# An FFN stage with its transposes on the DMA queue and its output made by VectorE alone

### What is the reference?

```python
def act_quant(x):
    scale = 127.0 / jnp.clip(jnp.max(jnp.abs(x), axis=-1, keepdims=True), EPS)
    return jnp.clip(jnp.round(x * scale), -128.0, 127.0) / scale

def weight_quant(w):
    scale = 1.0 / jnp.clip(jnp.mean(jnp.abs(w)), EPS)
    return jnp.clip(jnp.round(w * scale), -1.0, 1.0) / scale

def bitlinear(x, w):
    return jnp.einsum('bsd,hd->bsh', act_quant(x), weight_quant(w))
...
x = x + attention(layernorm(x), ctx)      # 16 heads of 128; rms norms of q and k; image and text keys apart
n = layernorm(x)
x = x + bitlinear(silu(bitlinear(n, w1)) * bitlinear(n, w3), w2)
```

### Which lines change?

The FFN is written anew: its loops are unrolled; both activation transposes are DMA transposes; x, the hidden rows and the outputs have two buffers and transposed x four; x is prepared three tiles ahead; the clamps are left out (as |x| times 127 over its maximum stays within the clamped range); the hidden maximum is one reduction of 1408 columns; the hidden rows are scaled and rounded by ScalarE; one VectorE operation scales the down product from PSUM and adds the residual. Its preparation begins 8 slots earlier in the last attention core, and the load of the first x tiles moves there. All inverse roots are made by VectorE, from a bit shift, a reciprocal and three Newton steps. The transpose and the store of a ternary weight are issued somewhat later in each head part. The diff, cut:

```diff
+            def turn_x(t):
+                sp.wait_ge(s_fxq, t + 1)
+                wait(sp, s_gu, 3 * (t - 3))
+                sp.dma_start_transpose(f_xqt[:, t % 4, :].rearrange("p (m r) -> p m r", r=P), f_xq[:, t % 2, :])\
+                  .then_inc(s_fxt[t % 4], 16)
+
+            def turn_hidden(t):
+                sp.wait_ge(s_hq, t + 1)
+                wait(sp, s_y, t - 1)
+                sp.dma_start_transpose(f_hqt[t % 2].rearrange("p (m r) -> p m r", r=P), f_hq[t % 2])\
+                  .then_inc(s_ht[t % 2], 16)
+
...
+            for t in range(TILES + 4):
+                if inside(t + FFN_AHEAD):
+                    turn_x(t + FFN_AHEAD)
+                if inside(t - 1):
+                    turn_hidden(t - 1)
+                if inside(t - 2):
+                    store_out(t - 2)
+            for r in range(2):
+                sp.wait_ge(s_fout[r], 16 * (TILES // 2))
 
...
             def x_quant(t):
 
-                rwait(pool, s_fa, (t + 1) * FA_PER)
-                rwait(pool, s_fxq, t + CR1)
-                pool.tensor_scalar(f_xr, f_x, fhs[:, 0:1], MAGIC, ALU.mult, ALU.add).then_inc(s_fxr, 1)
-                rwait(pool, s_fxr, t * 2 + 1 + CR1)
-                pool.tensor_scalar(f_xr, f_xr, MAGIC + 127.0, MAGIC - 128.0, ALU.min, ALU.max).then_inc(s_fxr, 1)
-                rwait(pool, s_fxr, t * 2 + 2 + CR1)
-                rwait(pool, s_fxe, t + CR1)
-                pool.tensor_scalar(f_xq, f_xr, MAGIC, None, ALU.subtract).then_inc(s_fxq, 1)
-
-            def final(t):
-
-                rwait(pool, s_fyr, t + 1 + CR1)
-                rwait(pool, s_fout, 16 * t + CR1)
-                pool.tensor_tensor(f_y, f_d, xrow(t), ALU.add).then_inc(s_fy, 1)
-
-            def body(t):
-                if inside(t - 3):
-                    final(t - 3)
-                if inside(t + 2):
-                    x_quant(t + 2)
-
-            x_quant(0)
-            x_quant(1)
-            ffn_tiles(pool, body)
+                pool.wait_ge(s_fxs, t + 1)
+                pool.tensor_scalar(f_x[:, t % 2, :], f_x[:, t % 2, :], fxs[:, 2, t:t + 1], MAGIC, ALU.mult, ALU.add)\
+                    .then_inc(s_fxr, 1)
+                pool.wait_ge(s_fxr, t + 1)
+                if t >= 2:
+                    pool.wait_ge(s_fxt[(t - 2) % 4], 16 * ((t - 2) // 4 + 1))
+                pool.tensor_scalar(f_xq[:, t % 2, :], f_x[:, t % 2, :], MAGIC, None, ALU.subtract).then_inc(s_fxq, 1)
+
+            for t in range(FFN_AHEAD):
+                x_quant(t)
+            for t in range(TILES + 4):
+                if inside(t + FFN_AHEAD):
+                    x_quant(t + FFN_AHEAD)
 
...
+            def hidden_round(t):
+
+                act.wait_ge(s_hs, t + 1)
+                wait(act, s_hq, t)
+                act.activation(f_h2, f_h[t % 2], ACT.Identity, scale=fhm[:, 2, t:t + 1], bias=magic[:, 0:1])\
+                   .then_inc(s_hr, 1)
+
+            def hidden_whole(t):
+
+                act.wait_ge(s_hr, t + 1)
+                if t >= 2:
+                    act.wait_ge(s_ht[t % 2], 16 * (t // 2))
+                act.activation(f_hq[t % 2], f_h2, ACT.Identity, bias=unmagic[:, 0:1]).then_inc(s_hq, 1)
+
+            act.activation(csc[:, 0:1], tiny[:, :], ACT.Square).then_inc(s_warm, 1)
...
-            def body(t):
-                if inside(t - 3):
-                    down_scaled(t - 3)
-                if inside(t - 2):
-                    h_evac(t - 2)
+            for t in range(TILES + 4):
                 if inside(t):
                     silu(t, 0)
                 if inside(t - 1):
-                    h_quant(t - 1)
+                    hidden_round(t - 1)
                 if inside(t):
                     silu(t, 1)
+                if inside(t - 1):
+                    hidden_whole(t - 1)
+                if inside(t):
                     silu(t, 2)
-                if inside(t + 1):
-                    x_evac(t + 1)
-                if t_is(t, 0):
-                    ffn_root(1)
-                    act.wait_ge(s_xall[0], 16)
-                if t_is(t, 1):
-                    act.wait_ge(s_lnf, 2 * LNF_STEPS)
-                    act.wait_ge(s_xall[1], 16)
-                    act.wait_ge(s_xall[2], 16)
-                if inside(t + 3):
-                    x_norm(t + 3)
-
-            x_evac(0)
-            ffn_tiles(act, body)
+                if inside(t + FFN_AHEAD + 1):
+                    x_norm(t + FFN_AHEAD + 1)
 
...
+            def inverse_root(y, x, r, w):
+
+                step(dve.tensor_scalar(r.bitcast(U32), x.bitcast(U32), 1, None, ALU.logical_shift_right))
+                step(dve.tensor_scalar(r, r, 0.9714 * 2.0 ** 63.5, None, ALU.mult))
+                step(dve.reciprocal(y, r))
+                for _ in range(3):
+                    step(dve.tensor_tensor(w, y, y, ALU.mult))
+                    step(dve.scalar_tensor_tensor(out=r, in0=w, scalar=-0.5, in1=x, op0=ALU.mult, op1=ALU.mult))
+                    step(dve.scalar_tensor_tensor(out=y, in0=r, scalar=1.5, in1=y, op0=ALU.add, op1=ALU.mult))
 
...
+            def x_scale(t):
+
+                dve.wait_ge(s_fxn, t + 1)
+                step(dve.tensor_reduce(fxs[:, 0, t:t + 1], f_x[:, t % 2, :], AX.X, ALU.max,
+                                       apply_absolute_value=True))
+                step(dve.tensor_scalar(fxs[:, 1, t:t + 1], fxs[:, 0, t:t + 1], EPS_Q, 1.0 / 127.0, ALU.max, ALU.mult))
+                dve.tensor_scalar(ffac[:, 0:2, t:t + 1].rearrange("p a b -> p (a b)"), msc[:, 0:2],
+                                  fxs[:, 1, t:t + 1], None, ALU.mult).then_inc(s_fxm, 1)
+                dve.reciprocal(fxs[:, 2, t:t + 1], fxs[:, 1, t:t + 1]).then_inc(s_fxs, 1)
 
             def hidden(t, f):
 
                 c0, n = FCH[f]
-                dve.wait_ge(s_sil, t * 3 + f + 1)
-                rwait(dve, s_hr, 2 * t + CR1)
-                dve.scalar_tensor_tensor(out=f_h[:, c0:c0 + n], in0=bank[2 + 2 * (f % 2)][:, 0:n],
-                                         scalar=ffac[:, 1, bass.ds(t, 1)], in1=f_sg[:, c0:c0 + n],
+                dve.wait_ge(s_sil, 3 * t + f + 1)
+                dve.wait_ge(s_fxm, t + 1)
+                wait(dve, s_hr, t - 1)
+                dve.scalar_tensor_tensor(out=f_h[t % 2][:, c0:c0 + n], in0=up_bank(f)[:, 0:n],
+                                         scalar=ffac[:, 1, t:t + 1], in1=f_sg[:, c0:c0 + n],
                                          op0=ALU.mult, op1=ALU.mult).then_inc(s_h, 1)
 
-            def hidden_max(t, f):
-                c0, n = FCH[f]
-                rwait(dve, s_h, t * 3 + f + 1 + CR3)
-                dve.tensor_reduce(fmx[:, 2 + f:3 + f], f_h[:, c0:c0 + n], AX.X, ALU.max,
-                                  apply_absolute_value=True).then_inc(s_fc, 1)
-
-            def h_scale(t):
-                m = [3]
-
-                def go(ins, hold=True):
-                    m[0] += 1
-                    ins.then_inc(s_fc, 1)
-                    if hold:
-                        rwait(dve, s_fc, t * FC_PER + m[0])
-
-                rwait(dve, s_fc, t * FC_PER + 3)
-                go(dve.tensor_scalar(fmx[:, 5:6], fmx[:, 2:3], fmx[:, 3:4], fmx[:, 4:5], ALU.max, ALU.max))
-                go(dve.tensor_scalar(fmx[:, 5:6], fmx[:, 5:6], EPS_Q, 1.0 / 127.0, ALU.max, ALU.mult))
-                go(dve.tensor_scalar(ffac[:, 2, bass.ds(t, 1)], msc[:, 2:3], fmx[:, 5:6], None, ALU.mult), False)
-                go(dve.reciprocal(fhs[:, 1:2], fmx[:, 5:6]))
-                assert m[0] == FC_PER, m[0]
-
-                rwait(dve, s_hq, t + CR1)
-                dve.tensor_scalar(f_h2, f_h, fhs[:, 1:2], MAGIC, ALU.mult, ALU.add).then_inc(s_hr, 1)
-                rwait(dve, s_hr, 2 * t + 1 + CR1)
-                dve.tensor_scalar(f_h2, f_h2, MAGIC + 127.0, MAGIC - 128.0, ALU.min, ALU.max).then_inc(s_hr, 1)
+            def hidden_scale(t):
+
+                dve.wait_ge(s_h, 3 * t + 3)
+                step(dve.tensor_reduce(fhm[:, 0, t:t + 1], f_h[t % 2], AX.X, ALU.max, apply_absolute_value=True))
+                step(dve.tensor_scalar(fhm[:, 1, t:t + 1], fhm[:, 0, t:t + 1], EPS_Q, 1.0 / 127.0, ALU.max, ALU.mult))
+                dve.reciprocal(fhm[:, 2, t:t + 1], fhm[:, 1, t:t + 1]).then_inc(s_hs, 1)
+                step(dve.tensor_scalar(ffac[:, 2, t:t + 1], msc[:, 2:3], fhm[:, 1, t:t + 1], None, ALU.mult))
+
+            def out_rows(t):
+
+                dve.wait_ge(s_y, t + 1)
+                if t >= 2:
+                    dve.wait_ge(s_fout[t % 2], 16 * (t // 2))
+                dve.wait_ge(s_xall[t // (TILES - NT)], 16)
+                dve.scalar_tensor_tensor(out=f_y[t % 2], in0=down_bank(t), scalar=ffac[:, 2, t:t + 1], in1=xrow(t),
+                                         op0=ALU.mult, op1=ALU.add).then_inc(s_fy, 1)
 
...
-            def body(t):
+            for t in range(TILES + 2):
                 if inside(t):
                     hidden(t, 0)
-                if inside(t + 2):
-                    x_max(t + 2)
```

(150 more changed lines are left out.)

174 lines of the change are left out of this document (58 added, 116 removed).

### What does the profiler show before the change?

The page is one execution under the profiler, slowest core; times in us unless marked ns, Lnnn a source line. Parts: engine busy times, 40 slices in busy tenths (PEclk is TensorE's granted clock), DMA queues, the critical chain, the costliest instruction groups (busy, mean ns, idle before and its releaser), DMA issues.

```text
span 1347.1 us, 22568 instructions
## 1 busy us (share of the span) xinstructions
PE 1209.7 (90%) x6487; PEld 631.6 (47%) x6503; DVE 1100.5 (82%) x2969; ACT 923.2 (69%) x2077; POOL 518.9 (39%) x1020
## 2 busy tenths in 40 slices
PE   4976289999998999999989999999999999968886
PEld 2465144444446744344467443444674444434443
DVE  5897669999658699997685999976858999678885
ACT  6999938876176578772775787726746877357774
POOL 1332115555123445551233455512343555224541
PEclk8987699999999999999999999999989999989999
DMA  9759569897746479988465799875556996910001
GB/s 353 274 213 392 207 221 198 188 211 145 214 163 181 188 198 194 219 157 217 185 166 214 191 193 219 157 199 194 159 238 169 208 188 126 301 48 31 23 31 40
DMA packets 347744, 249.60 MB, mean 185 GB/s; under 512 B 291153, under 2 KB 308177, under 8 KB 336370
## 3 DMA queue, kind: packets, MB, share of 16 engines
q1 hardware_dynamic: 347368, 248.22, 68.2%
q10 hardware_dynamic: 266, 0.08, 0.0%
HBM read 138.91 MB, written 36.86 MB: 130 GB/s over the span
## 4 chain that ended last, share of the span: by engine, by line
PE 37%; DVE 23%; issue 14%; ACT 7%; POOL 3%; DMA 2%; SPq 2%; DVEq 0%; POOLq 0%; ACTq 0%
PE psum L1799 12%; PE psum L1801 11%; PE psum L1800 11%; DVE ring L1632 4%; ACT ring L1095 4%; POOL snmax L865 2%; DVE ring L1616 2%; DVE qt L1740 2%; DVE qt L1711 1%; SPq L661 1%; PE psum L2028 1%; DVE qt L1738 1%; DMA ws<-w_split 1%; DVE xres L1582 1%; DVE acc_q L1427 1%
## 5 line engine op out<-in xcount | busy, mean ns | idle before, releaser
L1095 ACT ACTIVATE ring<-ring,snmax 128x257 f32<-128x257 f32 (+1 forms) x512 | 254.7, 499 | 108.7 <-POOL snmax L865 108.7
L1799 PE MATMUL psum<-xc,ws 128*128 128x255 f16 (+2 forms) x768 | 243.7, 317 | 41.0 <-issue 13.4
L1800 PE MATMUL psum<-xc,ws 128*128 128x255 f16 (+2 forms) x768 | 243.7, 317 | 0.0
L1801 PE MATMUL psum<-xc,ws 128*128 128x255 f16 (+2 forms) x768 | 243.4, 317 | 0.0
L1616 DVE CUSTOM_DVE_ANT_0 ring<-psum,rob,rq 128x257 f32<-128x257 f32 (+1 forms) x512 | 225.2, 477 | 3.0 <-PE psum L1801 3.0
L1632 DVE SCALAR_TENSOR_TENSOR ring<-ring,srp 128x257 f16<-128x257 f32 (+1 forms) x512 | 222.9, 480 | 0.4 <-ACT ring L1104 0.3
L865 POOL TENSOR_SCALAR snmax<-smax 128x2 f32<-128x2 f32 x256 | 85.3, 333 | 244.1 <-DVE smax L1616 243.9
L875 POOL TENSOR_SCALAR ring<-ring,srec 128x255 f16<-128x255 f32 x256 | 140.9, 550 | 25.1 <-DMA pt<-ring 0.9
L1104 ACT ACTIVATE ring<-ring,srp 128x257 f16<-128x257 f32 x256 | 127.7, 499 | 1.5 <-POOL srp L871 1.5
L1799 PEld LDWEIGHTS psum<-xc,ws 128*128 128x128 f16 x768 | 77.8, 101 | 83.0 <-issue 34.7
L1799 PE MATMUL psum<-pt,vt 128*128 128x512 f16 x256 | 97.0, 379 | 7.7 <-DMA pt<-ring 6.7
(11 more groups left out here) (260 smaller groups left out, 2583.0 us busy)
## 6 DMA issues: line engine op xcount, KB each, us to landing
ws<-w_split SPq DMA_DIRECT2D x50, 1024.0 KB, 6.3
ws<-w_split SPq DMA_DIRECT2D x60, 512.0 KB, 5.3
w_split<-ws SPq DMA_DIRECT2D x16, 1024.0 KB, 5.5
w_split<-pt SPq DMA_DIRECT2D x8, 1024.0 KB, 9.0
vt<-in_L_ffn_w_dram SPq DMA_DIRECT2D x8, 704.0 KB, 9.1
ffn_t<-vt SPq DMA_DIRECT2D x3, 1408.0 KB, 11.0
qt<-in_L_xattn_q_w_dram SPq DMA_DIRECT2D x8, 512.0 KB, 9.5
vt<-in_ctx_dram SPq DMA_DIRECT2D x4, 1024.0 KB, 6.0
```

The costliest lines, as they stand in the source:

```text
L1095: e = act.activation(exps(n)[:, c0:c1], exps(n)[:, c0:c1], ACT.Exp, bias=snmax[:, n % 8, k:k + 1], accum_out=ssum[:, n % 8, k:k + 1])
L1799: pe.matmul(dst, lh, rh, start=first, stop=False)
L1800: pe.matmul(dst, lh, rl, start=False, stop=False)
L1801: return pe.matmul(dst, ll, rh, start=False, stop=last)
```

### How fast was the old version?

| what | value |
|---|---|
| time, median of 3 | 1347.59 us (1345.94 to 1347.84) |
| the profiled execution: its time | 1348.93 us |
| the profiled execution: its span | 1347.1 us |
| TensorE busy | 1209.7 us, 90% |
| VectorE busy | 1100.5 us, 82% |
| ScalarE busy | 923.2 us, 69% |
| GpSimd busy | 518.9 us, 39% |
| 1220 to 1347 us: TensorE / VectorE / ScalarE / GpSimd busy | 105.2 / 99.3 / 82.8 / 54.5 of 127 us |
| mean granted TensorE clock | 0.969 of full speed |

### What happened to the run time?

New time over old: 0.9742, so faster.

The changed kernel takes 1312.63 us (median of 4, 1310.21 to 1314.46), the kernel before 1347.71 us. The ratio is 0.9742 (95% interval 0.9724 to 0.9759): 35.1 us, or 2.6%, faster.

What follows compares the result with a forecast made beforehand. The prediction took VectorE to bound the old FFN loop and TensorE the new one: 25 us saved by the period and 5 by first tiles, less 3 given back and 1 lost in attention, gave 1321 us, range 1311 to 1331.

Steps and rivals of the forecast that it cites:

- Period per tile: FFN loop over 16 row tiles: falls from 9.2 to about 7.6 us with TensorE setting it, saving 25 us.
- The price of 0.227 us per 512-wide matmul: TensorE in the FFN: 54.6/241 per matmul, so 5.0 us for gate and up plus 2.5 for down, 7.5 us.
- VectorE bounds the loop: FFN loop before the change: VectorE sets the 9.2 us period; without both full-width passes its load becomes 6.5 us.
- The loop ScalarE, VectorE, ScalarE at 7.1 us: New FFN loop: silu, product, maximum and two passes take about 7.1 us per tile, below TensorE's 7.5.
- The output on VectorE: FFN output: GpSimd's add moves to VectorE, fused, adding about 0.75 us per tile to its load.
- Attention: Inverse roots: twelve VectorE steps of about 0.2 us replace GpSimd's 1.0 us power and four steps; perhaps 1 us lost.
- First tiles and tail: FFN ends: slow first tiles save some 5 us; queued x transposes and the last tile's serial tail give back about 3.
- Hidden transposes of at most 4.5 us: FFN DMA transposes of 1,408 columns: at most 4.5 us each, overlapping a later tile's gate and up.
- the forecast's way to the other side: FFN hidden transposes in one queue take some 8 us, stall TensorE every tile; period passes 9.3, about 1352 us; slower: 0.03.

### Why the time came out as it did, and where the prediction was off

**The main cause.** The kernel became 35.1 us faster mainly because the FFN's loop no longer goes round a chain of dependent steps over VectorE, TensorE and ScalarE (9.17 us per tile) but streams TensorE without a gap (7.13 us per tile at its shortest, 7.17 on average). Over 15 intervals that is 30.6 us; the FFN as a whole gained 28.7 us, as its start, its first tiles and its tail moved too. That TensorE sets the new period was measured from both sides: with 5 of 11 down matmuls left out it fell to 6.78 us, and with 15 matmuls of 128 columns added it rose to 7.97. The way there was measured in steps from the kernel before: with its clamps dropped and the hidden scaling on ScalarE it took 9.75 us per tile and 1352.2 us in all; two hidden buffers on top brought 8.94 and 1340.0 us; the changed kernel has 7.13 and 1312.6 us.

What makes the last 1.8 us was not taken apart in single steps. In the kernel of 8.94 us the loop is ScalarE's row of work, with one wait of 1.14 us per tile for the x in its single buffer. In that row stand the copies of both transposes out of PSUM, 2.1 us per tile (0.59 + 1.02 + 0.49 before), and the down product's scaling (0.67); the change takes the copies off ScalarE, as the DMA queue makes the transposes, and gives x two buffers. TensorE, busy 93% there, loses its 15 transposes; with the time of them added again the changed kernel ran at 7.97. Put back into the changed kernel one at a time, the time of these transposes costs 0.84 us per tile, the shared bank pair about 0.1 and the output on ScalarE and GpSimd nothing. These prices hold for a loop that TensorE holds; they are not parts of the 1.8 us.

**Period per tile: direction right, a term mis-sized.** The forecast was 7.6 us with TensorE as the limit. TensorE is the limit, at 7.13. The price of 0.227 us per 512-wide matmul was mis-sized, as it was taken as busy time over count. Where TensorE streams in the changed kernel, that division still gives 0.226 (32.5 us over 144 matmuls), though the bursts follow one another faster: the busy time of a group holds the end of each burst, which overlaps the next (4.92 us are shown as busy where the next burst starts after 4.75). By the starts, 24 gate and up matmuls take 4.75 us and 11 down matmuls 2.37 us, 0.216 for each of 512 columns. This is 0.37 us per tile; the rest of the 0.47 was the forecast's own rounding up from 7.5 to 7.6.

**"VectorE bounds the loop": only half of the reason.** Before, VectorE was busy 88% of the steady part, and TensorE as well; neither was full. VectorE did 5.4 of the 9.2 us of the chain, and the two passes (2.8 us) stood on it. But with both passes taken off it (the clamp dropped, the scaling on ScalarE) VectorE was busy 55%, and the loop took 9.75 us, since the rounding on ScalarE, the single hidden buffer and TensorE's order made a longer round; with a second hidden buffer it still took 8.94 us, 0.23 below the start. Relief of VectorE in this form was therefore worth little without the rest of the change. What dropping the clamp alone brings, with the scaling left on VectorE, was not run; by its place on the chain it could be up to 1.8 us per tile, an estimate. The forecast counted loads and checked only the new loop for its chain, not the old one, and came out near since the change cut these chains together. The Trainium skill, Perfetto Trace Analysis, "Optimization Strategy", says that the same gap recurring on the engine that should be saturated can mean that there isn't room in SBUF or PSUM for the next tile. The runs agree in direction: the second hidden buffer, with the loop unrolled for it, was worth 0.81 us per tile and the third bank pair about 0.1.

**The loop ScalarE, VectorE, ScalarE at 7.1 us: close, some 0.4 too high.** With TensorE's work cut to 6.05 us per tile the tiles came every 6.69 to 7.07 us, so the next limit lies just below TensorE's. The changed kernel's own first tiles come 6.69 us apart.

**The output on VectorE: no effect.** The forecast only counted its 0.75 us of load. Put back on ScalarE and GpSimd, the kernel took 1312.35 us against 1312.63. That half of the title is not what made the kernel faster; the transposes on the DMA queue are part of what did.

**Attention: forecast 1 us lost, measured 5.7 us gained; the step that failed.** The forecast compared the root's own instructions (twelve VectorE steps of 0.2 us against a power of 1.0 us and four steps) and left out both what GpSimd's instruction sets off and the moved ternary transpose. In the kernel before, TensorE waits 4.3 to 4.7 us in each later batch for weights issued behind the ternary weight's DMA transpose, and GpSimd stands 7.1 to 8.1 us ahead of the power operation for the q norms (7.33 us in the last batch). TensorE's wait in the last batch:

```profile
979.01 0.37 PE L1799 MATMUL psum<-xc,ws 128*128 128x257 f16 x1 [4.43 <-issue]
```

Issuing the transpose after the loads removes the first. GpSimd's stop remains after the change, now before the first bias addition:

```profile
982.53 1.26 POOL L812 TENSOR_TENSOR xres<-xres,rob 128x512 f32<-128x512 f32 x1 [7.17 <-issue]
```

The two edits need each other. With the power roots put back alone, GpSimd's stop comes about 5 us earlier in its batch, begins while the transpose is still in flight (for its last 1.2 to 1.6 us) and lasts 11.9 to 12.8 us, and the kernel takes 1326.9 us. With the old order put back alone, both stops come one after the other and it takes 1330.5 us. TensorE's waits in the second, third and last batch show it:

| kernel | for weights, us | for the sum of the k squares, us |
|---|---|---|
| before | 4.65, 4.33, 4.43 | none |
| changed | none of 1.9 or more | 2.37, 3.16, 5.17 |
| changed, power roots back | none of 1.9 or more | 6.90, 7.77, 9.83 |
| changed, old order back | 4.39, 3.60, 4.13 | 2.08, 2.21, 5.03 |

A wait costs more than its length, since TensorE often comes back at half clock: the granted clock was 0.52 in the 5 us behind the 4.43 us wait and 0.50 in the 4.8 us behind that of 5.17. Together the edits are 5.7 us better than the old pair, but not batch by batch: the scores start 1.5 us earlier in the first batch, 5.7 in the second, 5.9 in the third, 5.3 in the last. From the second batch on, the gain no longer grows, as the changed kernel's wait has become as long as the one that it lost.

The stop itself: the Trainium skill, GPSIMD Engine Reference, "Instruction dispatch", says that the first call of a freshly loaded kernel waits about 6 us for its code, without an instruction to show for it. The traces are in keeping with it, with 6.8 to 8.1 us where the stop began after the transpose had landed; that code is loaded there is not shown. That the transpose in flight lengthens the stop to about 12 us is inferred: with the power roots back it was issued in the last batch at 970.3 us and landed 13.8 us later, and the stop began at 982.5 and ended at 994.6. It was so in all three later batches, but no run separated the two. Busy DMA engines alone do not do it: in the changed kernel they were busy 99% of 972 to 984 us, and the stop there was 7.17 us.

**First tiles and tail: the signs partly off.** The forecast had 5 us saved and 3 given back. From the end of the attention to the first hidden rounding it was 10.9 us before and 8.1 after (2.8 saved); from the last rounding to the end 15.4 and 14.9. But the changed loop lost more on its way: the 16 roundings lie 117.1 us apart, 15 times 7.13 is 107.0, so 10.1 us were lost, against 4.9 before (142.5 against 137.6). The last batch's statistics and root on VectorE (5.5 us) made one interval of 11.35 us. Another was 11.94 us, where TensorE stood 3.42 us and came back at half clock; that wait was for a hidden transpose, as the next paragraph tells.

**Hidden transposes of at most 4.5 us, hidden by the pipeline: right on size, right in the steady part only.** Each landed 3.6 us after its issue began (the issue itself takes 1.4 us), and the steady chain never touches the DMA queue. But TensorE stood 12.7 us of the FFN ahead of its down products, all outside the steady part, each time until a hidden transpose landed: 3.12 and 3.42 us in the first tiles, 2.30 and 3.81 in the tail. For the wait of 3.42 us the hidden rows were rounded by 1207.2 us, and their transpose was issued only at 1215.03, since the queue's order has the transpose of x ahead of it, and the scale of that x was made only behind the last batch's statistics on VectorE:

```profile
1213.75 1.19 SPq L746 DMA_TRANSPOSE xc<-acc_k  x1
1215.03 1.42 SPq L752 DMA_TRANSPOSE pt<-pt  x1
```

So the forecast's way to the other side, transposes held in one queue that stall TensorE, did happen in single tiles, but not with 8 us per transpose and not in every tile.

**The sum.** Forecast: 25 saved by the period, 5 by the first tiles, 3 given back there and in the tail, 1 lost in attention, 26 in all. Measured in the profiled executions: 30.6 by the period, 2.8 by the start, 0.5 by the tail and 5.7 in attention, less 5.2 more lost in the first tiles, 34.4 us in all (1347.1 less 1312.7). The forecast of 1321 us, with 1311 to 1331 as its range, held the result 1.6 us inside its lower end. The period was 5.6 us short and the attention 6.7, while first tiles and tail together were 3.9 us too kind (2 saved forecast, 1.9 lost measured); that they partly cancelled is luck.

### What carries over to other kernels?

When no engine is full in a loop, follow the chain of waits round once before pricing any load, and then the next one behind it: relief of VectorE by moving a pass to ScalarE made this kernel slower while a single buffer tied one tile to the next, and a second buffer gave it back. Then price that engine's work by the starts of its bursts in a stretch in which it streams, not by busy time over count. In a fixed issue order, look in the first tiles for a transfer that is ready but stands behind one that is not. Test parts of a large change in both directions: the fused output was worth nothing here, and two edits in the attention were each harmful without the other.

### What did the runs show of the hardware?

In each of the three later batches GpSimd stands 6.8 to 8.1 us, with no visible cause, ahead of its first TENSOR_TENSOR (power or add) after a reduction over partitions: in the kernel before, in the changed kernel and in the one with the old issue order. Casts and TENSOR_SCALAR show none of it. The way back has a stop as well: ahead of the next reduction over partitions GpSimd stands 5.8 to 6.1 us. Where the first stop began with the ternary transpose in flight (it landed 1.2 to 1.6 us later) it was 11.9 to 12.8 us.

TensorE's granted clock fell to 0.50 (1.2 GHz of its two levels, 1.2 and 2.4) after it had stood 3.42 us, and 11 matmuls then took 4.85 us in place of 2.54; the columns are those of the stretches above:

```profile
1212.00:1219.00 7.00, 3.58 (x19) 1.67 (x18) 6.08 (x14) 5.08 (x6) 3.21 (x4) 0.92 0.46 108
1219.00:1224.00 5.00, 5.00 (x13) 1.76 (x12) 2.60 (x6) 0.28 (x1) 0.60 (x1) 0.50 0.51 98
```

```profile
1218.73 4.85 PE L1933 MATMUL psum<-ws,pt 128*128 128x512 bf16 x11 [3.42 <-issue]
...
1228.79 2.54 PE L1933 MATMUL psum<-ws,pt 128*128 128x512 bf16 x11
```

A wait of 3.42 us thus cost some 2.3 us more. The last tile's down product ran the same way: 4.85 us after a wait of 3.81 us, while the one ahead of it took 2.53 us after a wait of 2.30 us. The length of the wait alone does not tell: with the power roots put back, the same 11 matmuls took 2.53 us at a granted clock of 1.00 after a wait of 3.35 us, and with the output split again they took 4.14 us, at 0.60 on average, after a wait of 2.34 us.
